# Scan before low part on VectorE in fifteen steps of a batch's stretch

**Trace summary.** The page is one execution under the profiler, slowest core; times in us unless marked ns, Lnnn a source line. Parts: engine busy times, 40 slices in busy tenths (PEclk is TensorE's granted clock), DMA queues, the critical chain, the costliest instruction groups (busy, mean ns, idle before and its releaser), DMA issues. The chain is left out here.

```text
span 1475.8 us, 45293 instructions
## 1 busy us (share of the span) xinstructions
PE 1395.0 (95%) x17868; PEld 926.9 (63%) x17868; DVE 1214.5 (82%) x2724; ACT 1043.3 (71%) x2034; POOL 1136.0 (77%) x651
## 2 busy tenths in 40 slices
PE   4899999999999999999999999999999999999994
PEld 1266666666666665666666656666666656689994
DVE  6788887888888889988888899888888888865576
ACT  2677777777877877778777867777778767734344
POOL 4588887888787777989877888889887979714375
PEclk8799999999999999999999999999999999999997
DMA  5444444543333332433233223333333325133222
GB/s 172 119 115 138 138 138 119 173 127 92 80 87 95 80 78 75 111 78 87 72 95 85 71 69 92 84 84 83 81 94 83 84 77 166 29 116 97 63 63 71
DMA packets 104081, 142.31 MB, mean 96 GB/s; under 512 B 16960, under 2 KB 51520, under 8 KB 103488
## 3 DMA queue, kind: packets, MB, share of 16 engines
q1 hardware_dynamic: 100800, 133.13, 33.6%
q0 software_dynamic: 3072, 6.30, 1.5%
HBM read 20.49 MB, written 24.38 MB: 30 GB/s over the span
## 5 line engine op out<-in xcount | busy, mean ns | idle before, releaser
L1253 ACT ACTIVATE probs<-psum 128x512 f32<-128x512 f32 x1024 | 618.1, 606 | 239.1 <-PE psum L969 238.6
L2035 POOL TENSOR_TENSOR probs_lo<-probs 128x1024 f16<-128x1024 f32 x295 | 643.9, 2187 | 161.3 <-ACT probs L1253 157.5
L988 PE MATMUL psum<-cv,probs 128*128 128x66 f16 x4096 | 475.2, 192 | 5.0 <-DVE probs_lo L1592 3.6
L990 PE MATMUL psum<-cv,probs 128*128 128x64 f16 x4096 | 474.9, 193 | 0.0
L992 PE MATMUL psum<-cv,probs_lo 128*128 128x66 f16 x4096 | 473.6, 192 | 0.0
L1556 DVE CUSTOM_DVE_ANT_0 scan_out<-psum,ahead 128x512 f16<-128x512 f32 x512 | 347.4, 686 | 129.2 <-PE psum L861 115.7
L990 PEld LDWEIGHTS psum<-cv,probs 128*128 128x128 bf16 x4096 | 379.7, 97 | 109.8 <-issue 2.2
L988 PEld LDWEIGHTS psum<-cv,probs 128*128 128x128 bf16 x4096 | 384.9, 97 | 66.1 <-DVE probs_lo L1592 5.7
L967 PE MATMUL psum<-q_both,k_twice 128*128 128x512 f16 x1024 | 387.6, 379 | 3.2 <-ACT probs L1253 3.2
L969 PE MATMUL psum<-q_max,k_ones 65*128 65x512 f16 x1024 | 390.0, 381 | 0.0
L992 PEld LDWEIGHTS psum<-cv,probs_lo 128*128 128x128 f16 x4096 | 379.4, 98 | 0.0
(11 more groups left out here) (223 smaller groups left out, 1762.9 us busy)
## 6 DMA issues: line engine op xcount, KB each, us to landing
t_swapped<-t_sin SPq DMA_DIRECT2D x248, 128.0 KB, 2.0
k_twice<-qk_hi SPq DMA_DIRECT2D x128, 128.0 KB
slots<-oacc SPq DMA_DIRECT2D x25, 512.0 KB, 3.1
q_lone<-qk_hi SPq DMA_DIRECT2D x64, 128.0 KB, 2.3
q_both<-qk_hi SPq DMA_DIRECT2D x64, 128.0 KB
q_both<-qk_lo SPq DMA_DIRECT2D x64, 128.0 KB
q_max<-qk_hi SPq DMA_DIRECT2D x64, 128.0 KB
k_ones<-qk_lo SPq DMA_DIRECT2D x64, 128.0 KB
```

Of the source, the lines that this page charges most:

```text
L988: pe.matmul(acc, high[:, q * P:(q + 1) * P, 1], v[:, 0:VLO], start=opens, stop=False, skip_group_check=True)
L990: pe.matmul(acc[:, 0:DH], high[:, q * P:(q + 1) * P, 1], v[:, VLO:VW], start=False, stop=False, skip_group_check=True)
L1253: act.activation(probs[s % 4][:, i, :], score_ps[tile % SCORE_BANKS], ACT.Exp, scale=SCALE).then_inc(probs_done, 1)
L2035: pool.tensor_tensor(probs_lo[s % 4][:].rearrange("p a n -> p (a n)"), p, p.bitcast(BF16).rearrange("p (n two) -> p n two", two=2)[:, :, 1 ...
```

**Timings so far.**

| what | value |
|---|---|
| median of 3 runs | 1478.99 us (1474.14 to 1482.34) |
| profiled execution, its own time | 1477.81 us |
| its span | 1475.8 us |
| TensorE, matmul | 1395.0 us busy (95%) |
| VectorE | 1214.5 us busy (82%) |
| ScalarE | 1043.3 us busy (71%) |
| GpSimd | 1136.0 us busy (77%) |

**Reference program.**

```python
scores = jnp.einsum('bhqd,bhkd->bhqk', q, k) * scale
attn = jax.nn.softmax(scores, axis=-1)
out = jnp.einsum('bhqk,bhkd->bhqd', attn, v)
# behind the attention, once per batch
probs_BSE = jax.nn.softmax(logits_BSE.astype(jnp.float32), axis=-1)
weights_BSK, indices_BSK = jax.lax.top_k(probs_BSE, TOP_K)
```

**Change tried.** In the batches behind the first, 15 of the 128 steps of a batch's 8 groups put VectorE's scan ahead of the low part, and ahead of the normalising where the step has one. They are steps 5, 7, 9 of the batch's first group; 11, 13, 15 of the second, third and fifth; 5 of the fourth; 13 and 15 of the sixth. Over three batches that makes 45 steps. The other engines' programs stay as they are.

```diff
+SCAN_FIRST = ((3, 5), (4, 11), (4, 13), (4, 15), (5, 13), (5, 15), (2, 11), (2, 13), (2, 15), (1, 11), (1, 13), (1, 15))
...
+def scan_first(g, s):
+
+    epoch, r = divmod(g, PAIRS)
+    if not epoch:
+        return False
+    return (r, s) in SCAN_FIRST or g % PAIRS == 0 and s in (5, 7, 9)
...
+                    early = scan_first(g, s)
+                    if g < LAST and early:
+                        scan(g + 1, s)
                     lagged(g, s, g > 0)
-                    if g < LAST:
+                    if g < LAST and not early:
                         scan(g + 1, s)
```

**After the run.** Change in run time: +2.4%.

| | before | after |
|---|---|---|
| median | 1478.85 us (10 runs, 1474.14 to 1483.31) | 1514.44 us (10 runs, 1508.35 to 1521.6) |
| ratio, 95% interval | | 1.024 (1.0215 to 1.0264) |
| span of the profiled execution | 1475.8 us | 1509.8 us |

The change makes the kernel 35.6 us slower. The programs of the other engines are the same, so the two profiles can be read line by line; the numbers of the lines move by 11 (TensorE, ScalarE, VectorE) and 14 (GpSimd).

A forecast was written before the change was run, and what follows sets the result against it. The prediction took TensorE to bound the kernel where the change acts. It took 1.8 us a batch, 5.5 us for three, from 1479 us, with nothing net elsewhere, giving 1473.5 us, range 1466 to 1482.

The forecast's parts named there:

- these stretches: Window from 740 to 1080 us: TensorE, busy 331.91 of 340 us, bounds; VectorE matters only where it falls behind.
- the routing stretch: Once in each of three batches: scan first ends TensorE waits of 1.82 and 0.71 us; net 1.8 us a batch.
- The work of VectorE stays the same: Routing stretch: reordering leaves VectorE's work unchanged, the low part ends 0.7 us later, some 0.7 us taken back.
- the 2.19, 2.25 and 2.50 us of its rows: Low parts ahead of late scans: 2.25 and 2.50 us in the routing stretch, 2.19 us at 747.41.
- as nothing net: Other chosen steps: scan late but little TensorE waiting, and VectorE might stand some tenths; counted as no net change.
- The way to the other side: Scan inputs not ready, low parts late at value products: 45 times 0.48 us less 5.5 gives 1495 us; slower 0.08.

**Why the prediction was wrong.**

The measured outcome is 35.6 us slower, 1478.85 to 1514.44 us (ratio 1.024, 1.0215 to 1.0264), where 5.5 us faster was forecast. The main cause is that VectorE's low part (the 128x1024 subtraction that writes probs_lo), put behind the scan (which takes the row maxima of a tile), starts when GpSimd is already in a pass over operands of the same kind, and in the rows read ends only 1.09 us after that pass. With GpSimd's low-part passes cut to an eighth of their columns the same reordering cost 6.8 us (1450.86 to 1457.69 us), so about 29 of the 36 us need those passes. Part of these 29 came by TensorE's clock, which fell to half speed (1.2 instead of 2.4 GHz) for 24 us of the changed kernel's trace, most of it while or just after TensorE stood for VectorE, and for 3.4 us before; from these lengths it is an estimated 9 us. With the passes cut it did not fall in either order.

- That TensorE bounds the kernel in these stretches and that VectorE matters where it falls behind held: the large new waits are TensorE's for VectorE, 15.8 us where the maxima are turned (2.6 before) and 9.8 us at the projections (none before).
- That the scan ahead of the low part takes away TensorE's waits in the routing stretch (the fifth group of a later batch) held in the trace: 1.82 and 0.71 us went, 0.55 us came, and with these steps alone changed the scan products waited 9.9 us over the run instead of 16.8. The forecast made of it 5.5 us over three batches. Measured alone it was 1477.26 against 1476.51 us, ratio 1.0001 (0.9973 to 1.0029), so a gain of over 4 us is excluded and a smaller one not shown. This term was too large, but it was not what failed.
- The step that failed: "The work of VectorE stays the same". The same 217 low parts took 385.1 instead of 356.3 us. Alone one takes 1.22 us; where it starts 0.17 us behind a GpSimd pass of 1.88 us it took 2.80, and one that met three passes in a row took 7.04. In the trace of before the durations already varied between 1.2 and 3.3 us, and the forecast read the 2.19, 2.25 and 2.50 us of its rows as fixed prices. All three ended 1.08 us after a GpSimd instruction; the collision could be read ahead of the change. It also worked the other way: the low part of 2.50 us in the routing stretch took 1.22 once it was moved.
- The step that followed from it: all steps outside the routing stretch were counted "as nothing net". With step 5 of the fourth of a batch's eight groups alone reordered, three steps in the run, the kernel took 1489.49 us, 12.8 us more; with step 15 of the second, third and sixth groups alone 1496.26 us, 17.4 us more (ratio 1.0118, 1.0083 to 1.0154). The two make 30.2 of the 35.6 us. In both the low part had started ahead of GpSimd's pass and came to start just behind it. In step 5 it had filled a gap in which the scan's input was not there (813.45 us, the pass at 815.61); in step 15 it had been 1.06 us ahead (756.89 and 757.95) and was then 0.19 us behind.
- The way to the other side was seen, 45 steps of standing at 0.48 us, priced up to 1495 us. The price was of the wrong thing. With the old order kept, but the low part held in the 45 steps until the scan's inputs had come, VectorE stood 19.8 us ahead of low parts and the kernel took 1483.48 us, only 5.6 us more. In step 5 of the fourth group it stood 1.59 us, as long as in the changed kernel, yet the low part still began 0.48 us ahead of GpSimd's pass and took 1.23 us. There the scan's 0.69 us decides who comes first. So the standing by itself has a price, but a small one.
- A term that the sum did not have at all is the clock. A wait of TensorE was priced at its own length. With step 5 alone reordered its three waits at the projection made 7.1 us, and the kernel lost 12.8, with TensorE's clock at half speed for 10.2 us more than before.

The remaining 5 us (35.6 less 30.2; 3 by the medians) lie in the first group's steps 5, 7, 9 and in steps 11 and 13 of other groups, which were not run by themselves. The trace of the changed kernel points at the former: its lag behind the kernel before rises by 2.0, 1.5 and 2.3 us over steps 5 to 9 of the first group. In batch 1 step 15 moves no low part on VectorE, and with step 15 alone changed no lag arose there, while it rose by 19 us over the two batches behind it.

**What to carry to other kernels.**

Before moving an elementwise instruction on VectorE, see whether its duration varies in the profile at one and the same shape; if it does, look at what GpSimd does at that moment, before and after the move. If each long one ends at one and the same distance behind an instruction of GpSimd, its duration is a wait, and a move changes it. An early slot in which an instruction fills a gap can be worth more than the priority of the one behind it: a scan whose input is not ready gains nothing by standing first. A wait of TensorE can cost more than its length, as the granted clock behind it may be half. And choose such steps one at a time from the stall they remove, since three of the 45 here cost 12.8 us.

**What the runs showed of the hardware.**

- A VectorE subtraction of 128x1024 with two SBUF inputs that met a GpSimd pass of the same kind ended 1.09 us after that pass whatever its length: passes of 0.39, 1.88 and three of together 5.59 us gave 1.31, 2.80 and 7.04 us. In the trace of before all 104 low parts longer than 1.35 us ended 1.0 to 1.2 us after a GpSimd instruction. Met the other way round, VectorE kept its 1.23 us and GpSimd's pass went from 1.88 to 2.49 us.
- The same section of the Trainium skill, "SBUF — State Buffer", "Who interferes with whom", calls the ports that VectorE and GpSimd share an exclusive lock and says: "Issue order, not op shape, decides who blocks." The pairs above agree. The low part of 7.04 us does not as its rows stand: it begins at 928.17, 0.36 us before the first of the three passes, while GpSimd was issuing an indirect DMA (927.25 to 928.50), and still waited through all three. In the same step of the kernel before, a low part that began 0.31 us into such a DMA (917.14, the DMA 916.83 to 918.08) took only 1.21 us. The measurement decides, with the caution that GpSimd's spans are rough; why VectorE lost its turn three times was not tried.
- The clock that TensorE was granted fell from 2.4 to 1.2 GHz in the middle of the run: for 3.4 us before and 24 us after the change, and not at all from 100 to 1430 us with GpSimd's passes cut. It fell while or behind waits of 1.42 to 6.29 us in four of the five stretches of the changed kernel; ahead of the fifth, at 1320.6 us, no wait shows, and a wait of 2.38 us at 826.65 was not followed by one. At half clock TensorE did 35 products in 5.50 us, and 92 in 6.00 us at full clock right behind.
- Cutting GpSimd's passes made the old order 27 us faster (1478.28 to 1450.86 us), though TensorE had waited for GpSimd's low parts only 1.2 us in the whole run. VectorE's low parts fell from 356.3 to 297.3 us. GpSimd's own results also came sooner, and the share of each was not told apart.
